# Attention scores issued behind the first row of the next convolution's products, and six more history rows

### What does this kernel compute?

```python
def _attention(x, k, v):
    q = x.mean((-2, -1))
    if k is None:
        return (x, q[:, None, :], x[:, None])
    scores = jnp.einsum('bc,btc->bt', q, k) / jnp.sqrt(jnp.float32(q.shape[-1]))
    w = jax.nn.softmax(scores, axis=-1)
    ctx = jnp.einsum('bt,btchw->bchw', w, v)
    xo = x + ctx
    return (xo, jnp.concatenate([k, q[:, None, :]], axis=1), jnp.concatenate([v, xo[:, None]], axis=1))
...
for idx in range(L):
    x = jax.nn.relu(lax.conv_general_dilated(x, conv_w[idx], (1, 1), 'SAME', dimension_numbers=dn) + conv_b[idx][None, :, None, None])
    seq = x.mean((-2, -1))
    nh, nc = _dsu(seq, ht[0], ct[0], p)
    ht, ct = (nh[None], nc[None])
    h_in, c_in = (ht[-1], ct[-1])
    if idx != 0:
        hx, cx = (h_in[0], c_in[0])
        kh, _ = _dsu(k, hx, cx, p)
        k = k * kh
        pooled = v.mean((-2, -1))
        vh, _ = _dsu(pooled, hx, cx, p)
        v = v * vh[..., None, None]
    x, k, v = _attention(x, k, v)
return x
```

### What does the change do?

Scores behind the first row, 39 history rows.

`product` takes the list of kernel rows. `begin` does the middle row alone (three matmuls), then come the scores of the task of two slots ago, then `begin_others` does the two other rows (six matmuls) and signals `first_done`. `HIST` goes from 33 to 39, which the planner and the allocation of rows both read. The scratch of software transfers, which no transfer of this kernel uses, is set to 256 bytes, and the rows take its bytes.

```diff
-HIST = 33
+HIST = 39
...
-            def product(t, m, bank, fresh=False):
+            def product(t, m, bank, fresh=False, rows=(1, 0, 2)):
...
-                for row in (1, 0, 2):
+                for row in rows:
...
             def begin(t):
+
                 if t.leads:
                     pe.wait_ge(w_ready, 3 * (t.layer + 1))
                 wait_pair(pe, t)
                 pe.wait_ge(mid_rounded, t.number + 1)
                 pe.wait_ge(first_rest, t.number + 1)
-                product(t, 0, sum_bank(t), fresh=True).then_inc(first_done, 1)
+                product(t, 0, sum_bank(t), fresh=True, rows=(1,))
+
+            def begin_others(t):
+                product(t, 0, sum_bank(t), rows=(0, 2)).then_inc(first_done, 1)
...
             def step(slot):
...
-                if behind and behind.layer and slot > SCRATCH_FREE:
-                    scores(behind)
                 if quad:
                     joint_first(quad)
                 if lead:
                     own_first("seq", lead)
                 if cur is not None:
                     begin(cur)
+                if behind and behind.layer and slot > SCRATCH_FREE:
+                    scores(behind)
+                if cur is not None:
+                    begin_others(cur)
...
-    nc = bacc.Bacc("TRN2", target_bir_lowering=False, num_devices=1)
+    nc = bacc.Bacc("TRN2", target_bir_lowering=False, num_devices=1, dynamic_dma_scratch_size=256)
```

### What did one profiled run look like?

The page is one execution under the profiler, slowest core; times in us unless marked ns, Lnnn a source line. Parts: engine busy times, 40 slices in busy tenths (PEclk is TensorE's granted clock), DMA queues, the critical chain, the costliest instruction groups (busy, mean ns, idle before and its releaser), DMA issues.

```text
span 2183.9 us, 30626 instructions
## 1 busy us (share of the span) xinstructions
PE 2039.6 (93%) x9179; PEld 1545.5 (71%) x9179; DVE 1743.6 (80%) x3131; ACT 946.4 (43%) x2987; POOL 721.1 (33%) x1298
## 2 busy tenths in 40 slices
PE   8999947899999999999999999999999999999985
PEld 7777735667777777777777777777777777777754
DVE  5667635989877888889888888888888887788998
ACT  4554412334434444444444444444444444444332
POOL 2333312233333333333333333333333333333331
PEclk9999967999999999999999999999999999999998
DMA  5331101112212212222211221222112221111110
GB/s 170 89 93 59 37 22 37 44 52 66 64 61 66 66 52 66 66 66 66 66 58 56 69 61 64 66 66 66 59 59 66 66 73 59 51 59 52 51 51 37
DMA packets 49556, 136.33 MB, mean 62 GB/s; under 512 B 6314, under 2 KB 6388, under 8 KB 49396
## 3 DMA queue, kind: packets, MB, share of 16 engines
q1 hardware_dynamic: 49396, 134.38, 19.7%
HBM read 118.37 MB, written 15.99 MB: 62 GB/s over the span
## 4 chain that ended last, share of the span: by engine, by line
PE 83%; DVE 9%; issue 3%; POOL 2%; ACT 2%; DMA 0%; ACTq 0%; DVEq 0%; SPq 0%; POOLq 0%
PE banks L550 77%; DVE hist_all L998 5%; PE banks L596 3%; PE banks L651 2%; PE banks L639 1%; DVE banks L931 1%; DVE mid_terms L951 1%; DVE banks L998 1%; POOL mid_lo L1123 1%; PE banks L623 0%; DVE mid_terms L952 0%; ACT banks L835 0%; POOL state L1114 0%; POOL state L1116 0%; ACT first_product L803 0%
## 5 line engine op out<-in xcount | busy, mean ns | idle before, releaser
L550 PE MATMUL banks<-end_terms,end_weight 128*128 128x378 f32 (+1 forms) x3072 | 1043.0, 489 | 4.8 <-DVE banks L931 4.0
L1123 POOL TENSOR_TENSOR mid_lo<-mid_terms,mid_hi 128x392 fp32r<-128x392 f32 x512 | 541.7, 1079 | 951.2 <-ACT mid_hi L738 894.0
L550 PEld LDWEIGHTS banks<-end_terms,end_weight 128*128 128x128 f32 x3072 | 575.5, 191 | 352.2 <-issue 15.1
L550 PE MATMUL banks<-mid_hi,w_hi 128*128 128x378 f32 (+1 forms) x1536 | 617.9, 402 | 49.8 <-POOL mid_lo L1123 33.4
L550 PE MATMUL banks<-mid_lo,w_hi 128*128 128x378 f32 (+1 forms) x1536 | 525.5, 342 | 0.0
L550 PE MATMUL banks<-mid_hi,w_lo 128*128 128x378 f32 (+1 forms) x1536 | 524.7, 342 | 0.0
L931 DVE TENSOR_TENSOR banks<-first_product,banks 128x392 f32<-128x392 f32 x256 | 145.6, 569 | 304.4 <-PE banks L550 302.4
L998 DVE SCALAR_TENSOR_TENSOR hist_all<-hist_all,factors 128x784 f32<-128x784 f32 x351 | 379.3, 1081 | 7.2
L835 ACT ACTIVATE banks<-banks,conv_bias 128x784 f32<-128x784 f32 x217 | 192.5, 887 | 403.8 <-PE banks L550 403.8
L550 PEld LDWEIGHTS banks<-mid_hi,w_hi 128*128 128x128 f32 x1536 | 295.2, 192 | 90.7 <-issue 27.3
L998 DVE SCALAR_TENSOR_TENSOR banks<-hist_all,factors,banks 128x784 f32<-128x784 f32 x328 | 340.0, 1037 | 6.1
(11 more groups left out here) (88 smaller groups left out, 1276.9 us busy)
## 6 DMA issues: line engine op xcount, KB each, us to landing
end_weight<-end_weights SPq DMA_DIRECT2D x256, 384.0 KB, 3.0
x_in<-in_x SPq DMA_DIRECT2D x32, 392.0 KB, 3.6
out<-hist_all SPq DMA_DIRECT2D x32, 392.0 KB, 4.0
hist_all<-in_L_conv_conv_w SPq DMA_DIRECT2D x8, 576.0 KB, 4.4
end_weights<-hist_all SPq DMA_DIRECT2D x8, 384.0 KB, 4.4
hist_all<-in_L_conv_ih_w SPq DMA_DIRECT2D x1, 48.0 KB
hist_all<-in_L_conv_hh_w SPq DMA_DIRECT2D x1, 48.0 KB
hist_all<-in_L_conv_conv_b SPq DMA_DIRECT2D x1, 4.0 KB
```

Of the source, the lines that this page charges most:

```text
L550: mm = nc.tensor.matmul(bank[:, o0 * HALF:o1 * HALF], w[:, 3 * (m % 2) + row, :], terms[:, m % 2, (o0 + row - 1) * HALF:(o1 + row - 1) * H ...
L1123: nc.gpsimd.tensor_tensor(mid_lo[t.n % 2][:, m, :], mid_terms[t.n % 2][:, m, :], mid_hi[t.n % 2][:, m, :].bitcast(f32), ALU.subtract).then ...
```

### How fast was the old version?

| | |
|---|---|
| time, median of 3 runs | 2181.93 us (2181.88 to 2186.43) |
| time of the profiled execution | 2185.77 us, span 2183.9 us |
| TensorE busy (matmul) | 2039.6 us, 93% of the span |
| TensorE weight load busy | 1545.5 us, 71% |
| VectorE busy | 1743.6 us, 80% |
| ScalarE busy | 946.4 us, 43% |
| GpSimd busy | 721.1 us, 33% |
| chain of waits that ended last | TensorE 83%, VectorE 9%, issue 3% |

### What happened to the run time?

Faster: a run takes 2.7% less time than it did.

| | before | after |
|---|---|---|
| time, median | 2183.01 us | 2122.67 us (2122.56 to 2128.28) |
| ratio | | 0.9727, 95% interval 0.9708 to 0.9747 |
| profiled execution, span | 2183.9 us | 2120.5 us (time 2122.56 us) |
| a task in the steady stretch | 7.866 us | 7.649 us |

The kernel became 60 us faster, where 72 had been forecast. The last row is the mean distance between the starts of ScalarE's ReLU of the 97th and the 209th task: both planners run the last 161 tasks in the same order, and one ReLU (L835 before, L841 after) stands for one task.

The account below looks back on a forecast made before the run. TensorE was taken as the limit in the steady stretch. 2182 - 40 (scores) - 30 (rows) = 2112 us; predicted 2110 us, range 2070 to 2145.

Parts of the forecast that it names:

- 40 us from the scores: Steady stretch: 205 scores products at 0.28 us make 57 us, of which 40 us were counted because VectorE would not follow every slot.
- 30 from the rows: From 275 to 330 us: six more rows move some 46 us of work there, some 15 us paid back, 30 left.
- That TensorE waited at the scores for the query: Steady slots: the scores' weight load waits for ScalarE's query, 0.45 us without weight loads; three conv matmuls, about 0.5 us, cover it.
- What one scores product saves: Each steady scores product: 0.45 us without weight loads less 0.17 us matmul spacing, so 0.28 us earlier for everything behind.
- What other engines take back: Steady stretch: VectorE, at 87.53 of 100 us, sees scores some 0.2 us later; 40 us counted of 57.
- That later scores cost something: Slower end, 0.06: VectorE sets the pace, scores 0.2 us later in 205 slots (41 us), heavier late layers; about 2200 us.
- That the rows fill the hole: From 275 to 330 us TensorE works 22.12 of 55 us; six more rows let about six tasks run, some 46 us.
- what is paid back: The first image's two rounds there: a full round of six slots lasts about 46 instead of 36 us, some 15 us lost.

### Why was the prediction right, and where its terms were off?

The kernel went from 2183.01 to 2122.67 us, ratio 0.9727 (0.9708 to 0.9747). The forecast was 2110 us, 40 us from the scores and 30 from the rows; the outcome lies inside its range of 2070 to 2145. The main cause is the first: in nearly every steady slot TensorE stood still for ScalarE's query, and three conv matmuls now run in that time. With this part alone the kernel took 2148.45 us, 34.8 us less than before, and a steady task went from 7.866 to 7.649 us. With the 39 rows alone it took 2161.28 us, 22.0 us less, and the steady task stayed at 7.867.

**That TensorE waited at the scores for the query: right.** Before, 161 of 165 scores' weight loads began 0.40 to 0.46 us after the start of the query's last instruction. With one conv matmul ahead of the scores instead of three, five of eight slots shrank by 0.18 us, one matmul's spacing; with three, by 0.39. The Trainium skill, "TensorE: Matmul & The Clock Gate", Part 3, "The mechanism", says that matmuls start in program order and are not reordered. This case's trace agrees: before, the conv matmuls behind the scores stood through 0.45 us without a weight load, though at most places of the cycle their own operands were there, as the 0.39 us show.

**What one scores product saves: too small.** The forecast took 0.45 us of idle weight loads less one spacing of 0.17, so 0.28 us. The slots that gain fully went from 7.62 to 7.23 us, which is 0.39. Between 900 and 1900 us the scores' first matmul started 0.49 us behind the matmul ahead of it and now starts 0.18 us behind it (medians), so the wait alone gives 0.31; the other 0.08, which the forecast left out, come behind it, where the next conv matmul follows the scores' first matmul after 0.14 us instead of 0.22.

**What other engines take back: right that something would, but by another wait than the one named, and too small.** The forecast took 57 us of gain and let VectorE hold back 17, because it sees the scores later. At 0.39 us the 205 products would be worth 80 us, and 34.8 came. In the trace of the kernel with the scores alone, the 160 tasks from the 73rd on save 34 us: 20 cycles of eight tasks, in each of which five slots lose 0.39 us, one 0.30, one nothing (it has no scores), and one grows by 0.50, 1.75 us in all. Before the 73rd task, in the hole and the stretch behind it where other waits end last, they save 3 us.

The slot that grows waits for GpSimd's low terms of the next product, with both parts 12.9 us in 16 waits between 900 and 1900 us. The later scores did not bring this wait about. Behind the ReLU that opens the slot before, VectorE's maximum starts after 5.22 us in both kernels, though its scores start 0.70 us later, and the conv matmul that needs the terms starts after 10.72 us before the change and 10.70 us after it. So in this slot the terms ended last, or nearly so, already before, and moving the scores gained nothing there. The weight load at 1200.95 us, from which the forecast took its 0.45 us for every slot, lies in just such a slot. VectorE's maximum, late behind its own passes, begins the chain, but the last link is GpSimd's order of work, state updates first: with the terms formed ahead of the updates that slot fell from 8.259 to 7.385 us and the time, with both parts of the change, to 2102.87 us (ratio 0.9612 to the kernel before, where the change as it stands gave 0.9727).

**That later scores cost something: right as a risk.** The way to a slower end was that scores later by 0.2 us would make VectorE set the pace. Three matmuls ahead are early enough; with all nine ahead the kernel took 2183.14 us, ratio 0.9998 (0.9986 to 1.0009) to the kernel before: five slots of eight kept a gain of 0.28 to 0.40 us or stood as before, two lost theirs, and one grew by 1.36, as VectorE's maximum there now started 6.09 us behind the ReLU instead of 5.22. Of the places timed, three matmuls ahead is the best.

**That the rows fill the hole: right; what is paid back: too small.** The planner now leaves 6 of 262 slots empty, where it left 14 of 270, and six more tasks are done before the leader's last layer, as forecast. Six tasks at 7.87 us are 47 us. But the leader's two rounds grew from 67.9 to 94.8 us in the kernel with the rows alone, 27 us instead of the forecast 15: the round that is now full took 53.1 us and not 46, and the next, with one task more, 41.6 instead of 33.5. That leaves 20 us at the leader's last layer. The medians are 22.0 us apart and the two traces 26.8, so in the traces some 7 us more come from behind that layer; there the planner fills two more slots, which the forecast did not count, and no run parts them from the six. Part of the growth is seen in the second round: TensorE now waits 14.98 us for the leader's terms, where it waited 10.82. In the 15.0 us of that wait in the kernel with both parts VectorE works 12.77 us, most of it on attention passes:

```profile
346.80:361.80 15.00, 0.03 (x1) 0.02 (x1) 12.77 (x19) 1.40 (x4) 1.15 (x2) 0.50 0.00 0
```

(The columns are the stretch, its length, then busy us and instructions of the matmuls, the weight loads, VectorE, ScalarE and GpSimd, the clock, the DMA share and GB/s.) In the trace five passes of another task, from 345.78 to 351.11 us, stand ahead of the leader's six. That they lengthen the wait is a reading; no run took them away.

### What carries over to other kernels?

In this kernel a small matmul that waited held ready work behind it, 0.39 us in most slots: put as much ready work ahead of such an instruction as its wait is long, and no more, since whoever needs its result then becomes late in turn, as with all nine matmuls ahead. Before counting such a wait times its number of slots, look slot by slot at what would end second last, on every engine of the chain, and do not take the price from one slot; here one slot of eight gave back 0.50 us of the 2.25 that the others had gained, and a reordering on GpSimd got it back. A hole in a schedule that is filled with work lengthens the chain that made the hole: count the gain as the work moved less that growth, here 47 less 27 us.

### What did the runs show that had not been expected?

Behind the long waits of the hole the granted clock of TensorE is at the lower of its two levels, 0.50 (1.2 GHz). Before the change, after 9.75 us of waiting, the leader's 18 middle matmuls came at half the pace:

```profile
297.00:305.00 8.00, 6.45 (x18) 5.48 (x18) 0.53 (x1) 0.50 (x1) 1.09 (x2) 0.50 0.01 2
```

There one such matmul follows the last by 0.32 us, in the steady stretch, at the upper level (2.4 GHz), by 0.17 to 0.18. With 39 rows alone the first of the leader's rounds runs at full clock, 1.00, and only the second does not, 0.63 in the mean:

```profile
277.00:332.00 55.00, 51.26 (x240) 38.52 (x239) 42.94 (x78) 22.67 (x77) 18.15 (x42) 1.00 0.12 37
332.00:374.00 42.00, 21.45 (x72) 14.82 (x70) 21.57 (x33) 7.54 (x24) 7.30 (x16) 0.63 0.06 19
```

So the filled hole gave back some clock as well as time (the stretch from 275 to 330 us had 0.63 before); this was no term of the forecast, and no run measured what it is worth.
